# Output projection of attention: chunks of 96 and 96 channels become 128 and 64, with the 64-channel products in two 64-row tiles

**Profile.** The page is one execution under the profiler, slowest core; times in us unless marked ns, Lnnn a source line. Parts: engine busy times, 40 slices in busy tenths (PEclk is TensorE's granted clock), DMA queues, the critical chain, the costliest instruction groups (busy, mean ns, idle before and its releaser), DMA issues. The chain is left out here.

```text
span 3506.8 us, 89520 instructions
## 1 busy us (share of the span) xinstructions
PE 3168.5 (90%) x35304; PEld 2870.8 (82%) x35304; DVE 1808.5 (52%) x4287; ACT 1262.8 (36%) x2038; POOL 1102.4 (31%) x1640
## 2 busy tenths in 40 slices
PE   7999999999999866659999869999999999599999
PEld 6888888888888756549999758888888888499999
DVE  4666666666666555543433235555555554344443
ACT  1333333333333311123333225555554544133332
POOL 3333333333333346630000145444554443100000
PEclk9999999999999955569999979999999999699999
DMA  2222222222222142311221112222222221111111
GB/s 91 77 70 79 81 79 70 79 79 71 77 81 79 41 156 81 93 57 55 58 59 55 56 47 67 67 67 67 67 68 67 67 66 46 58 49 48 48 48 38
DMA packets 177852, 237.55 MB, mean 68 GB/s; under 512 B 40802, under 2 KB 163938, under 8 KB 177506
## 3 DMA queue, kind: packets, MB, share of 16 engines
q1 hardware_dynamic: 161122, 213.09, 18.7%
q0 software_dynamic: 16384, 19.54, 2.0%
HBM read 147.92 MB, written 83.26 MB: 66 GB/s over the span
## 5 line engine op out<-in xcount | busy, mean ns | idle before, releaser
L601 PE MATMUL a_bank<-a_QKT 17*70 17x70 f32 (+3 forms) x12288 | 503.2, 293 | 47.1 <-DVE a_mx L497 24.6
L601 PEld LDWEIGHTS a_bank<-a_QKT 17*70 17x70 f32 (+3 forms) x12288 | 389.0, 162 | 146.6 <-issue 124.7
L700 PE MATMUL a_bank<-a_wqkv,a_xs 128*70 128x288 f32 (+5 forms) x2560 | 429.6, 316 | 0.5 <-DVE a_mx L497 0.5
L298 POOL TENSOR_SCALAR_AFFINE_SELECT a_probs<-a_probs 128x256 f32<-128x256 f32 (+2 forms) x768 | 387.5, 540 | 102.1 <-ACT a_probs L428 78.2
L700 PEld LDWEIGHTS a_bank<-a_wqkv,a_xs 128*128 128x128 f32 (+1 forms) x2560 | 360.0, 172 | 11.1 <-issue 0.6
L497 DVE TENSOR_REDUCE a_mx<-a_bank 128x8 f32<-128x1584 f32 x128 | 231.4, 1808 | 264.2 <-PE a_bank L601 264.2
L637 PE MATMUL a_bank<-a_w_tok,a_patches 128*128 128x192 f32 x1536 | 308.2, 338 | 18.2 <-DVE a_wqkv L462 16.3
L341 POOL TENSOR_TENSOR a_qkv<-a_rc,a_rs 128x384 f32<-128x384 f32 (+1 forms) x128 | 138.9, 1085 | 512.2 <-DVE a_rs L489 512.2
L637 PEld LDWEIGHTS a_bank<-a_w_tok,a_patches 128*128 128x128 f32 x1536 | 246.4, 192 | 25.3 <-issue 19.2
L1136 PE MATMUL f_ps_y<-f_w,f_hid 128*128 128x192 f32 x1536 | 257.3, 328 | 0.7 <-ACT f_hid L1003 0.7
L1136 PEld LDWEIGHTS f_ps_y<-f_w,f_hid 128*128 128x128 f32 x1536 | 248.7, 190 | 2.4 <-ACT f_hid L1003 1.0
(11 more groups left out here) (171 smaller groups left out, 5485.3 us busy)
## 6 DMA issues: line engine op xcount, KB each, us to landing
a_patches<-in_patches SPq DMA_DIRECT2D x64, 768.0 KB, 4.4
h_attn<-a_y SPq DMA_DIRECT2D x128, 192.0 KB, 1.9
h_embed<-a_h SPq DMA_DIRECT2D x64, 192.0 KB, 1.8
a_h_res<-h_embed SPq DMA_DIRECT2D x64, 192.0 KB, 4.4
r_h<-h_attn SPq DMA_DIRECT2D x32, 384.0 KB
a_h_before<-h_attn SPq DMA_DIRECT2D x64, 192.0 KB, 2.4
h_experts<-a_h SPq DMA_DIRECT2D x64, 192.0 KB, 2.6
a_h_res<-h_experts SPq DMA_DIRECT2D x64, 192.0 KB, 2.5
```

What stands on the lines that cost most here:

```text
L298: return nc.gpsimd.affine_select(out=probs, in_=probs, compare_op=ALU.is_ge, fill=0.0, base=0, pattern=[[0, n], [1, probs.shape[-1]]], cha ...
L601: return mm(out, QKT[i % 4][lanes, left, l0:l1], QKT[i % 4][lanes, right, r0:r1], tile_position=(32 * j, 0), skip_group_check=True, **flags)
L700: last = mm(bank[0:n, b + j, 0:wide[j]], xs[i % 2][:, x, t * P:t * P + n].bitcast(F32R), wqkv[:, ws, j * wide[0]:j * wide[0] + wide[j]].bi ...
```

**Old kernel.**

| what | before |
|---|---|
| time, median of 3 runs | 3517.08 us (3512.4 to 3517.78) |
| profiled execution, its own time | 3508.54 us |
| its span | 3506.8 us |
| TensorE matmul busy (PE) | 3168.5 us, 90% |
| TensorE weight loads busy (PEld) | 2870.8 us, 82% |
| VectorE busy (DVE) | 1808.5 us, 52% |
| ScalarE busy (ACT) | 1262.8 us, 36% |
| GpSimd busy (POOL) | 1102.4 us, 31% |
| output projection (L837) | 1024 instructions, 207.8 us busy |
| transposes ahead of it (L619) | 512 instructions, 111.3 us busy |

**Task.**

```python
def _L1_attn_ref(x, wq, wk, wv, wo):
    ...
    score = jnp.einsum('bhqd,bhkd->bhqk', q, k) / jnp.float32(np.sqrt(dh))
    causal = jnp.triu(jnp.ones((S, S), dtype=bool), k=1)
    score = score + jnp.where(causal, jnp.float32(NEG), jnp.float32(0.0))
    attn = jax.nn.softmax(score, axis=-1)
    out = jnp.einsum('bhqk,bhkd->bhqd', attn, v)
    out = out.transpose(0, 2, 1, 3).reshape(B, S, D)
    return out @ wo.T
...
h = _L0_tok_ref(x, L0_tok_W, L0_tok_b)
h = jnp.concatenate([jnp.broadcast_to(cls_tok, (h.shape[0], 1, h.shape[2])), h], axis=1)
h = h + _L0_attn_ref(_layernorm(h, axis=-1), ...)
h = h + _L0_ffn_ref(_layernorm(h, axis=-1), ...)
h = h + _L1_attn_ref(_layernorm(h, axis=-1), ...)
h = h + _L1_ffn_ref(_layernorm(h, axis=-1), ...)
```

**Change tried.** The 192 channels of the head outputs were cut into two chunks of 96 for the projection's contraction. They are now cut into 128 and 64. The 64-channel chunk of the first token tile lies on partitions 0 to 63, that of the second token tile on partitions 64 to 127 (its transpose starts at channel 64 and takes 128 channels, so that the last 64 come to the upper half), and a copy of the weights' last 64 rows lies on both halves. The four 64-row products (two of them for each token tile, as recorded) name their row tile by `tile_position`. The two token tiles accumulate in banks 6 and 7, where both were in bank 6; the residual's addition reads both. `ON` has 256 columns, filled with ones at the start, which adds two fills to each layer.

```diff
@@ -126,7 +126,7 @@
         neg_half = sb("neg_half", [P, 2])
         w_in = sb("w_in", [P, 2, 3 * D])
         wqkv = sb("wqkv", [P, 4, 3 * D])
-        wo = sb("wo", [KC, 2, D])
+        wo = sb("wo", [P, 2, D])
         if rope:
             cos = sb("cos", [P, 2, D])
             sin = sb("sin", [P, 2, D])
@@ -157,8 +157,8 @@
         probs1 = [sb(f"probs1_{u}", [T1P, 4, GROUPS, T1P]) for u in range(2)]
         OT = [sb(f"OT{u}", [P, GROUPS, PADT]) for u in range(2)]
         inv = [sb(f"inv{u}", [P, 2, HEADS]) for u in range(2)]
-        ON = [sb(f"ON{u}", [P, 2, HEADS, DH]) for u in range(2)]
-        ONT = [sb(f"ONT{u}", [KC, 2, PADT]) for u in range(2)]
+        ON = [sb(f"ON{u}", [P, 2, D + DB]) for u in range(2)]
+        ONT = [sb(f"ONT{u}", [P, 2, PADT]) for u in range(2)]
         h_res = sb("h_res", [P, 2, 2, D])
         y = sb("y", [P, 2, 2, D])
 
@@ -192,7 +192,7 @@
         DEPTH = O + 1
         ROT = 3
         MDMA = 64
-        CONSTS = 13 + (not embed)
+        CONSTS = 15 + (not embed)
         block = ctx.enter_context(nc.Block())
 
         def item(s, stage):
@@ -272,15 +272,15 @@
 
             setup = [lambda: nc.gpsimd.memset(mask_q[:], 0.0), lambda: nc.gpsimd.memset(neg_half[:], -0.5)]
             setup += [lambda b=b: nc.gpsimd.memset(b[:], 0.0) for b in mx]
-            setup += [lambda b=b: nc.gpsimd.memset(b[:], 1.0) for b in OT + ONT + qkv]
+            setup += [lambda b=b: nc.gpsimd.memset(b[:], 1.0) for b in OT + ON + ONT + qkv]
             for n, fill in enumerate(setup):
                 at_least(pool, consts, n)
                 fill().then_inc(consts, 1)
-            pool.wait_ge(consts, 12)
+            pool.wait_ge(consts, 14)
             nc.gpsimd.affine_select(out=mask_q[:], in_=mask_q[:], compare_op=ALU.is_ge, fill=NEG, base=0,
                                     pattern=[[-1, P]], channel_multiplier=1).then_inc(consts, 1)
             if not embed:
-                pool.wait_ge(consts, 13)
+                pool.wait_ge(consts, 15)
                 nc.gpsimd.memset(gathered[:], 0.0).then_inc(consts, 1)
             pool.wait_ge(consts, CONSTS)
 
@@ -378,7 +378,7 @@
                     if i is not None:
                         act.wait_ge(ont_ps, i + 1)
                         at_least(act, y_ps, i - 1)
-                        nc.scalar.copy(ONT[i % 2][:, :, 0:TOKP], bank[0:KC, 4, 0:2 * TOKP].rearrange("p (c t) -> p c t", c=2))\
+                        nc.scalar.copy(ONT[i % 2][:, :, 0:TOKP], bank[:, 4, 0:2 * TOKP].rearrange("p (c t) -> p c t", c=2))\
                             .then_inc(ont_done, 1)
 
                 def first_part_of_tokens():
@@ -546,7 +546,7 @@
                         o = bank[:, 6:8, 0:2 * D].rearrange("p t (h e) -> p t h e", h=HEADS)
                         nc.vector.reciprocal(inv[i % 2][:], o[:, :, :, DH]).then_inc(inv_done, 1)
                         dve.wait_ge(inv_done, i + 1)
-                        nc.vector.tensor_tensor(ON[i % 2][:], o[:, :, :, 0:DH],
+                        nc.vector.tensor_tensor(ON[i % 2][:, :, 0:D].rearrange("p t (h d) -> p t h d", d=DH), o[:, :, :, 0:DH],
                                                 inv[i % 2][:, :, :, None].broadcast_to([P, 2, HEADS, DH]),
                                                 ALU.mult).then_inc(on_done, 1)
 
@@ -556,7 +556,7 @@
                         dve.wait_ge(y_ps, i + 1)
                         dve.wait_ge(hres_in, 16 * (i + 1))
                         at_least(dve, y_out, 16 * (i - 1))
-                        nc.vector.tensor_tensor(y[:, i % 2], bank[:, 6, 0:2 * D].rearrange("p (t d) -> p t d", t=2),
+                        nc.vector.tensor_tensor(y[:, i % 2], bank[:, 6:8, 0:D],
                                                 h_res[:, i % 2], ALU.add).then_inc(y_done, 1)
 
                 rests()
@@ -614,11 +614,10 @@
                         at_least(pe, ont_done, upto(s - 1, O))
                         at_least(pe, max_a, upto(s - 1, R))
                         at_least(pe, exp_a, upto(s - 1, K))
-                    for c in range(2):
-                        for t, n in ((0, P), (1, T1P)):
-                            last = nc.tensor.transpose(bank[0:KC, 4, c * TOKP + t * P:c * TOKP + t * P + n],
-                                                       ON[i % 2][0:n, t].rearrange("p h d -> p (h d)")[:, c * KC:(c + 1) * KC],
-                                                       ident[0:n, 0:n])
+                    for t, n, c1 in ((0, P, P), (1, T1P, DB)):
+                        nc.tensor.transpose(bank[:, 4, t * P:t * P + n], ON[i % 2][0:n, t, 0:P], ident[0:n, 0:n])
+                        last = nc.tensor.transpose(bank[:, 4, TOKP + t * P:TOKP + t * P + n],
+                                                   ON[i % 2][0:n, t, c1:c1 + P], ident[0:n, 0:n])
                     last.then_inc(ont_ps, 1)
 
                 def embedding(pieces):
@@ -833,9 +832,11 @@
                         at_least(pe, exp_a, upto(s, K))
                         at_least(pe, max_a, upto(s, R))
                     for t in range(2):
-                        for c in range(2):
-                            last = mm(bank[:, 6, t * D:(t + 1) * D], ONT[i % 2][:, c, t * P:(t + 1) * P], wo[:, c],
-                                      start=(c == 0), stop=(c == 1))
+                        mm(bank[:, 6 + t, 0:D], ONT[i % 2][:, 0, t * P:(t + 1) * P], wo[:, 0], start=True, stop=False)
+                    for t in range(2):
+                        lanes = slice(DB * t, DB * (t + 1))
+                        last = mm(bank[:, 6 + t, 0:D], ONT[i % 2][lanes, 1, t * P:(t + 1) * P], wo[lanes, 1],
+                                  start=False, stop=True, tile_position=(DB * t, 0))
                     last.then_inc(y_ps, 1)
 
                 def transpose_maxima():
@@ -1697,9 +1698,9 @@
     arrays = {
         "patches": patches, "tok_add": tok_add, "w_tok": chunks(x["L0_tok_W"].T, P),
         "wqkv0": stacked(np.concatenate([x["L0_attn_W_q"].T, x["L0_attn_W_k"].T, x["L0_attn_W_v"].T], axis=1)),
-        "wo0": chunks(x["L0_attn_W_o"].T, KC),
+        "wo0": stacked(x["L0_attn_W_o"].T),
         "wqkv1": stacked(np.concatenate([x["L1_attn_wq"].T, x["L1_attn_wk"].T, x["L1_attn_wv"].T], axis=1)),
-        "wo1": chunks(x["L1_attn_wo"].T, KC),
+        "wo1": stacked(x["L1_attn_wo"].T),
         "w1_0": np.stack([stacked(x["L0_ffn_W1"][e]) for e in range(EXPERTS)], axis=1),
         "b1_0": np.ascontiguousarray(x["L0_ffn_b1"].reshape(EXPERTS, HC, P).transpose(2, 0, 1)),
         "w2_0": np.ascontiguousarray(x["L0_ffn_W2"].reshape(EXPERTS, HC, P, D).transpose(2, 0, 1, 3)),
```

**Predicted.** TensorE was taken to bound both attention layers. Saving 17 to 22 us in the second and 1 us in the first, with about as much lost to fills, summed to 19 us: 3517 becomes 3498 us, range 3488 to 3513.

**After the run.** About level: a run takes 0.37% less time than it did.

The changed kernel takes 3499.4 us (median; 3493.73 to 3506.42) where the kernel before takes 3517.43 us. The ratio is 0.9963, with a 95% interval of 0.9945 to 0.9981: about 13 us less, 7 to 19 (the two medians stand 18 us apart, within that). The profiled execution of the changed kernel took 3504.69 us, with a span of 3502.9 us.

A forecast was written before the change was run, and what follows sets the result against it.

The forecast's parts named there:

- Four products of full height cost 0.70 us and would cost 0.35 to 0.44 as pairs: Output projection: four instructions in two 64-row tiles take two slots, 0.35 to 0.44 us for 0.70, saving 0.26 to 0.35 an image.
- The neighbouring score products in four row tiles gave the price of the pairs: Score products: 16 instructions of 198 columns in four side-by-side tiles take 0.88 us, four slots of 0.22 us.
- TensorE's own work is the second layer's step: Second attention layer: repeating waits precede the projection, so 64 images keep the saving, 17 to 22 us.
- The first layer keeps nothing: First attention layer: TensorE's 0.44 us wait for normalized tokens lengthens instead; only first and last steps gain, about 1 us.
- The extra fills lose about 1 us.: Extra fills, once a layer: predicted to lose about as much as the first layer's 1 us gain.
- The other way: Projection's two 64-row tiles take turns, each height change costs 0.1 us, about 3524 us over 64 steps; slower given 0.07.
- The sum: Whole kernel: 17 to 22 us second layer, plus 1 us first layer, less about 1 us fills: 19 us.

**Why the time was right and its reason wrong.**

The time was forecast at 3498 us and measured at 3499.4 us. The main cause of the gain is a shorter wait of TensorE for VectorE, 0.12 us in each step of the second attention layer, and not TensorE time saved in the output projection. In that layer the last product of the projection comes 0.12 us earlier after its first, so VectorE's addition of the residual ends 0.12 us earlier, and with it a wait of TensorE: its transposes of the heads write the bank that the addition reads. The second-layer step went from 14.39 to 14.27 us, 64 x 0.12 = 7.6 us. Moving that wait behind the first four transposes, which write another bank, in the kernel before, with the projection as it was, shortened the step to 14.22 us; with the same move in the changed kernel it is 14.24 us. So all of the second layer's gain in the common step goes through this wait; with the wait out of the way the change is worth nothing. That the forecast hit the whole time is luck.

- *Four products of full height cost 0.70 us and would cost 0.35 to 0.44 as pairs, saving 0.26 to 0.35 us an image.* This is the first step that failed. The overlap came (two 64-row products start 7 ns apart, and with both in one row tile the projection took 0.32 us longer), but the projection fell only from 1.40 to 1.37 us. Each change of the row-tile shape costs about 0.09 us ahead of it and up to 0.1 us behind it: products start 0.162 us apart in a run, 0.255 across the change to 64 rows, and 0.267 behind it. The loads show how: in a run the next load starts while the product ahead still streams, at a change it starts together with its own product, after 0.22 to 0.23 us in which no load runs. The changed kernel has two such changes more per image, and within the projection they took back 0.29 of the 0.32 us; the maxima's first transpose behind them paid another 0.05 us. The Trainium skill, page "TensorEngine Tiling (Array Packing)", section "Key Properties", says that changing the tiling mode drains TensorE; the trace agrees as far as the loads show it, with the 0.22 and 0.23 us.
- *The neighbouring score products in four row tiles gave the price of the pairs: four slots in 0.88 us, 0.22 each.* That 0.22 us is a mean over a run with a change of shape at both ends: its slots take 0.272, 0.167, 0.168 and 0.276 us, so the two edges add about 0.2 us to the run. A run of only two slots carries the same two edges. The 64-row products took 0.52 us, and the full ones ahead of them 0.09 more than before, 0.61 together where 0.35 to 0.44 was forecast; the four products that they replaced had cost 0.65, not 0.70, since the edge ahead of the whole projection is in that mean.
- *TensorE's own work is the second layer's step, so what it saves is kept.* Wrong in the part that mattered. From the projection's start to the tokens' transposes TensorE needs 1.93 us before and 1.95 after. What was shorter is the 0.49 us of those transposes, which became 0.36: 0.13 us of it was the wait for the addition. Little of that wait is left in the changed kernel, since with the wait moved the same transposes take 0.35. The list of waits did not name it, because the modelled ends of the matmuls ahead covered it. It shows by comparing distances of starts: the four transposes of the head outputs just ahead, as many and with as many columns, take 0.35 us to the next line, these 0.49.
- *The first layer keeps nothing, since TensorE waits there for VectorE's normalized tokens.* Right: 18.55 us a step before and after. But that wait was not the only one. The heads' transposes waited behind it for the addition in this layer too, 0.66 us from the tokens' transposes to the heads in place of 0.41, and moving that wait saved 0.28 us a step.
- *The extra fills lose about 1 us.* They lost about twice that: TensorE's first product starts at 17.42 us in all four traces with the fills and at 16.27 and 16.28 in the two without. In the second layer TensorE's first transpose comes 24.03 to 24.32 us after the layer's first fill, where it came 23.03 and 23.15: together 2 us and more.
- *The other way: the row tiles take turns and each change of height costs 0.1 us, 3524 us.* The tiles did not take turns. The sum charged one change a step (64 x 0.1 us = 6.4 us), while the change adds two, and each cost 0.15 to 0.2 us.
- *The sum.* Two errors met: the saving per image was too large by a factor of ten, and a gain by another way of 0.12 us a step was not foreseen. The medians of the steps explain 7.6 us less some 2 us of fills; the measured 13 us (7 to 19) is more. Much of the rest goes with the clock. The second layer's main part has single steps about 1.3 us longer than the common one, at a granted clock of 0.89 where the others have 1.00: nine in the trace of the kernel before, seven in that of the changed kernel. The nine executions of the kernel before whose clock is on record had a mean granted clock of 0.9261, the six of the changed kernel 0.9285. Among executions of one kernel the time falls by about 2.2 us for each 0.001 of it (an estimate, pooled over the executions of the kernel before, the changed one and the three variants with the wait moved; in the kernel before, 3516.04 us at 0.924 and 3508.16 at 0.929). The clocks are on record to 0.001 only, and single kernels with a spread of clocks give 1.8 to 3.3 us. At an equal clock the change gained about 7 us by the pooled figure (5 to 8 by the others), and the kernel before with the wait moved about 29, where the medians of its steps give 28. Whether the change makes the stretches at a lower clock rarer stays open.

**What to carry to other kernels.**

Before small products are put into row tiles, count the changes of tile shape that this adds and charge 0.15 to 0.2 us for each at this size (float32, 192 columns); group products of one shape. A price per slot that is taken from a run elsewhere has that run's edges in it: look at the distances within the run. A wait for a whole set of banks can be split: only the first instruction that writes the shared bank has to wait, and moving one such wait by four transposes brought about three times what the tiling did (38 against 13 us, and by the medians of the steps 28 against 8). And where an engine's list of waits is clean, compare the distance of starts of the same instructions at other places: a 0.13 us wait can hide under modelled ends.

**What the runs showed of the hardware.**

- A change of row-tile shape keeps the next weight load from running ahead: 0.21 to 0.23 us without a load in front of it, between 128 and 64 rows both ways and at both ends of the score products in four row tiles. Across it products start about 0.255 us apart, and the second one of the new shape starts 0.26 to 0.27 us after its first, not 0.162 (192 columns, float32). The first is recorded with 0.43 us in place of 0.33.
- Two 64-row products in two row tiles start 7 ns apart and stream together. Four in one row tile behave like full ones: 0.267 us once, then 0.162 each.
- The second layer's steps come in two lengths, the common one and one 1.28 us longer with a lower granted clock. The six traces have from none to nine of the latter in the layer's main part, 31 in all; every one has a mean granted clock of 0.89, and every other step there 1.00. The 0.89 is a mean over stretches at full and at half clock.
